# Both routings moved two and three rounds closer to their batch, first contexts loaded during the first experts

### What is the reference?

```python
x = x + causal_attention_16_heads(layernorm(x), ctx, ctx)                     # first attention
# first experts: 8 experts, 2 a token, chosen by distance to a centroid, hidden size 684
d2 = |xs|^2 + |centroid|^2 - 2 xs @ centroid.T ; dist = sqrt(max(d2, 1e-12))
w, sel = top_k(dist, 2) ; w = softmax(w)
x = x + sum_k w_k * ((silu(xs @ Wg + bg) * (xs @ W1 + b1)) @ W2 + b2)[sel_k]   # xs = layernorm(x)
# second attention: q, k, v from projections with biases, no softmax, no mask
score = q @ k.T / sqrt(16) ; x = x + (score @ v) @ Wo + bo                    # q from layernorm(x), k and v from ctx
# second experts: 16 experts, 4 a token, hidden size 128, and a shared expert
probs = softmax(xf @ gate_w.T) ; top_w = top_k(probs, 4) / their sum           # xf = layernorm(x)
x = x + sum_k top_w_k * ((silu(xf @ w1.T) * (xf @ w3.T)) @ w2.T)[k] + shared(xf)
```

### What does the change do?

First routing: out-normalisation, logits, distances, choose, prefix, place and scatter all come two rounds earlier. To that end the constants of the second normalisation are computed for two batches at a time instead of four. Second routing: normalisation out, its turning and the gate logits come one to two rounds earlier, row copies, choose, place and scatters three; `prefix` stands one round after `choose` and in mid-round, where it had stood in the same round, and `place` stands in mid-round too. `copies` has five buffers instead of four, the slot indices four. The first three contexts of the second attention are loaded in the first experts' phase, and its expert weights are loaded three rounds later. In the first experts' phase the output bias is waited for at its first addition and issued after the third tile's rows. Cut from the diff are further offsets of the same kind (9 becomes LAG = 7) and counts of loads (9 becomes 12).

```diff
@@ -170,9 +170,10 @@
     row_neg = sb("row_neg", [P, GROUPS, HPG])
     inv_sum = sb("inv_sum", [P, HEADS])
     ln1, ln2 = Named(), Named()
-    for ln, tag in ((ln1, "ln1"), (ln2, "ln2")):
-        ln.stat, ln.mv = sb(tag + "_stat", [P, 2, 6]), sb(tag + "_mv", [P, 2, MB, 2])
-        ln.v, ln.log, ln.r, ln.sq, ln.scale = (sb(f"{tag}_{n}", [P, 2, MB]) for n in ("v", "log", "r", "sq", "scale"))
+    for ln, tag, size in ((ln1, "ln1", (2, MB)), (ln2, "ln2", (4, 2))):
+        ln.ring, ln.group = size
+        ln.stat, ln.mv = sb(tag + "_stat", [P, 2, 6]), sb(tag + "_mv", [P, size[0], size[1], 2])
+        ln.v, ln.log, ln.r, ln.sq, ln.scale = (sb(f"{tag}_{n}", [P, size[0], size[1]]) for n in ("v", "log", "r", "sq", "scale"))
     x_sq = sb("x_sq", [P, 2, MB])
     cen_sq, cen_norm = sb("cen_sq", [P, CH, E0]), sb("cen_norm", [P, MB, E0])
     dist_sq, dist_log, dist_0, dist_tmp, dist_2 = (sb(f"dist_{n}", [P, MB, E0]) for n in ("sq", "log", "0", "tmp", "2"))
...
@@ -306,10 +307,10 @@
                 spread_keys(t + 2, 1)
             if 0 <= t + 1 < B:
                 spread_values(t + 1)
-            if 0 <= t - 7 < B:
-                prepare(t - 7)
-            if (t - 13) % MB < 2 and 0 <= (t - 13) // MB < MACROS:
-                m, half = (t - 13) // MB, (t - 13) % MB
+            if 0 <= t - 5 < B:
+                prepare(t - 5)
+            if (t - 11) % MB < 2 and 0 <= (t - 11) // MB < MACROS:
+                m, half = (t - 11) // MB, (t - 11) % MB
                 for b in range(MB * m + 2 * half, MB * m + 2 * half + 2):
                     scatter(b, 0)
                     scatter(b, 1)
...
@@ -377,16 +378,16 @@
                 m = t // MB + 1
                 act.wait_ge(var1_ready, m + 1)
                 root(ln1.v[:, m % 2, :], ln1.log[:, m % 2, :], ln1.r[:, m % 2, :], -0.5, rooted1)
-            if (t - 5) % MB == 0 and 0 <= (t - 5) // MB < MACROS:
-                m = (t - 5) // MB
+            if (t - 3) % 2 == 0 and 0 <= (t - 3) // 2 < B // 2:
+                m = (t - 3) // 2
                 act.wait_ge(var2_ready, m + 1)
-                root(ln2.v[:, m % 2, :], ln2.log[:, m % 2, :], ln2.r[:, m % 2, :], -0.5, rooted2)
-            if (t - 11) % MB == 0 and 0 <= (t - 11) // MB < MACROS:
-                m = (t - 11) // MB
+                root(ln2.v[:, m % 4, :], ln2.log[:, m % 4, :], ln2.r[:, m % 4, :], -0.5, rooted2)
+            if (t - 9) % MB == 0 and 0 <= (t - 9) // MB < MACROS:
+                m = (t - 9) // MB
                 act.wait_ge(dist_ready, m + 1)
                 root(dist_sq[:, :, :], dist_log[:, :, :], dist_0[:, :, :], 0.5, dist_rooted)
-            if (t - 12) % MB == 0 and 0 <= (t - 12) // MB < MACROS:
-                m = (t - 12) // MB
+            if (t - 10) % MB == 0 and 0 <= (t - 10) // MB < MACROS:
+                m = (t - 10) // MB
                 act.wait_ge(gap_ready, m + 1)
                 wait(act, slots_ready, m)
                 act.activation(gap_exp[:, :], gap[:, :], ACT.Exp, scale=0.5).then_inc(gap_exped, 1)
@@ -415,25 +416,25 @@
                 .then_inc(max_ready, 1)
 
         def stats(ln, x, b, done):
-            m, j = b // MB, b % MB
+            m, j = b // ln.group, b % ln.group
             wait(dve, done, b - 1)
             chain.link(dve.bn_stats(ln.stat[:, b % 2, :], x))
-            dve.bn_aggr(ln.mv[:, m % 2, j, :], ln.stat[:, b % 2, :]).then_inc(done, 1)
+            dve.bn_aggr(ln.mv[:, m % ln.ring, j, :], ln.stat[:, b % 2, :]).then_inc(done, 1)
 
         def variance(ln, m, done, ready):
-            dve.wait_ge(done, MB * m + MB)
-            dve.tensor_scalar(ln.v[:, m % 2, :], ln.mv[:, m % 2, :, 1:2].rearrange("p j o -> p (j o)"), EPS, None, ALU.add).then_inc(ready, 1)
+            dve.wait_ge(done, ln.group * (m + 1))
+            dve.tensor_scalar(ln.v[:, m % ln.ring, :], ln.mv[:, m % ln.ring, :, 1:2].rearrange("p j o -> p (j o)"), EPS, None, ALU.add).then_inc(ready, 1)
 
         def sharpen(ln, m, factor):
-            r, v, sq, scale = (a[:, m % 2, :] for a in (ln.r, ln.v, ln.sq, ln.scale))
+            r, v, sq, scale = (a[:, m % ln.ring, :] for a in (ln.r, ln.v, ln.sq, ln.scale))
             chain.link(dve.tensor_tensor(sq, r, r, ALU.mult))
             chain.link(dve.tensor_tensor(sq, sq, v, ALU.mult))
             chain.link(dve.tensor_scalar(sq, sq, -0.5 * factor, 1.5 * factor, ALU.mult, ALU.add))
             chain.link(dve.tensor_tensor(scale, sq, r, ALU.mult))
 
         def apply(ln, out, x, b, done):
-            m, j = b // MB, b % MB
-            dve.tensor_scalar(out, x, ln.mv[:, m % 2, j, 0:1], ln.scale[:, m % 2, j:j + 1], ALU.subtract, ALU.mult).then_inc(done, 1)
+            m, j = b // ln.group, b % ln.group
+            dve.tensor_scalar(out, x, ln.mv[:, m % ln.ring, j, 0:1], ln.scale[:, m % ln.ring, j:j + 1], ALU.subtract, ALU.mult).then_inc(done, 1)
 
         def stats_in(b):
             dve.wait_ge(x_got[b % 3], 16 * (b // 3) + 16)
@@ -522,25 +523,26 @@
                 sharpen(ln1, m, DK ** -0.5)
             if 0 <= t + 3 < B:
                 normalise_in(t + 3)
-            if (t - 6) % MB == 0 and 0 <= (t - 6) // MB < MACROS:
-                m = (t - 6) // MB
+            if (t - 4) % 2 == 0 and 0 <= (t - 4) // 2 < B // 2:
+                m = (t - 4) // 2
+                macro, j = m // 2, m % 2 * 2
                 dve.wait_ge(rooted2, m + 1)
                 sharpen(ln2, m, 1.0)
-                chain.link(dve.tensor_tensor(ln2.sq[:, m % 2, :], ln2.scale[:, m % 2, :], ln2.scale[:, m % 2, :], ALU.mult))
-                chain.link(dve.scalar_tensor_tensor(out=x_sq[:, m % 2, :], in0=ln2.sq[:, m % 2, :], scalar=float(DIM),
-                                                    in1=ln2.mv[:, m % 2, :, 1:2].rearrange("p j o -> p (j o)"), op0=ALU.mult, op1=ALU.mult))
-            if 0 <= t - 6 < B:
-                normalise_out(t - 6)
+                chain.link(dve.tensor_tensor(ln2.sq[:, m % 4, :], ln2.scale[:, m % 4, :], ln2.scale[:, m % 4, :], ALU.mult))
+                chain.link(dve.scalar_tensor_tensor(out=x_sq[:, macro % 2, j:j + 2], in0=ln2.sq[:, m % 4, :], scalar=float(DIM),
+                                                    in1=ln2.mv[:, m % 4, :, 1:2].rearrange("p j o -> p (j o)"), op0=ALU.mult, op1=ALU.mult))
+            if 0 <= t - 4 < B:
+                normalise_out(t - 4)
+            if (t - 9) % MB == 0 and 0 <= (t - 9) // MB < MACROS:
+                distances((t - 9) // MB)
+            if (t - 10) % MB == 0 and 0 <= (t - 10) // MB < MACROS:
+                choose((t - 10) // MB)
             if (t - 11) % MB == 0 and 0 <= (t - 11) // MB < MACROS:
-                distances((t - 11) // MB)
-            if (t - 12) % MB == 0 and 0 <= (t - 12) // MB < MACROS:
-                choose((t - 12) // MB)
-            if (t - 13) % MB == 0 and 0 <= (t - 13) // MB < MACROS:
-                place((t - 13) // MB)
+                place((t - 11) // MB)
             if 0 <= t - 2 < B:
                 stats_out(t - 2)
-                if (t - 5) % MB == 0:
-                    variance(ln2, (t - 5) // MB, stat2_done, var2_ready)
+                if (t - 3) % 2 == 0:
+                    variance(ln2, (t - 3) // 2, stat2_done, var2_ready)
             if 0 <= t + 7 < B:
                 stats_in(t + 7)
                 if (t + 4) % MB == 0:
...
@@ -616,19 +618,19 @@
                 pe.wait_ge(xn_ready, i + 1)
                 for k in range(CH):
                     last = pe.transpose(t_ps[1][:, k * P:(k + 1) * P], xn[:, i % 2, k * P:(k + 1) * P], K.ident[:, :])
-            if i >= 9:
-                pe.wait_ge(xs_ready, i - 8)
+            if i >= LAG:
+                pe.wait_ge(xs_ready, i - LAG + 1)
                 for k in range(CH):
-                    last = pe.transpose(t_ps[1][:, (CH + k) * P:(CH + k + 1) * P], xs[:, (i - 9) % XS, k * P:(k + 1) * P], K.ident[:, :])
+                    last = pe.transpose(t_ps[1][:, (CH + k) * P:(CH + k + 1) * P], xs[:, (i - LAG) % XS, k * P:(k + 1) * P], K.ident[:, :])
             last.then_inc(xq_done, 1)
 
         def logits(b):
             m, j = b // MB, b % MB
-            pe.wait_ge(xq_copied, b + 10)
+            pe.wait_ge(xq_copied, b + LAG + 1)
             wait(pe, lg_read, m)
             wait(pe, px_read, (b - 2) // MB)
             for k in range(CH):
-                last = pe.matmul(r_ps[:, j * E0:(j + 1) * E0], qx_t[:, (b + 9) % 2, CH + k, :], K.centroid_t[:, k, :],
+                last = pe.matmul(r_ps[:, j * E0:(j + 1) * E0], qx_t[:, (b + LAG) % 2, CH + k, :], K.centroid_t[:, k, :],
                                  start=(k == 0), stop=(k == CH - 1))
             last.then_inc(lg_done, 1)
 
...
@@ -665,10 +667,10 @@
             if 0 <= t < B:
                 turn_probs(t, 2)
                 values(t, 1)
-            if 0 <= t - 7 < B:
-                logits(t - 7)
-            if (t - 12) % MB == 0 and 0 <= (t - 12) // MB < MACROS:
-                prefix((t - 12) // MB)
+            if 0 <= t - 5 < B:
```

(118 more changed lines are left out.)

### What did one profiled run look like?

How to read it: one execution, slowest core, us unless ns; L and a number is a source line. 1 busy time by engine, 2 the same in 40 slices (tenths; PEclk the granted TensorE clock), 3 DMA queues, 4 the chain that set the end, 5 groups by cost and what they waited for, 6 DMA issues and landing times. The chain is left out here.

```text
span 1531.2 us, 33969 instructions
## 1 busy us (share of the span) xinstructions
PE 1322.6 (86%) x9028; PEld 1065.7 (70%) x9059; DVE 772.0 (50%) x2736; ACT 647.8 (42%) x2005; POOL 601.3 (39%) x805
## 2 busy tenths in 40 slices
PE   6888888843999999999999979989971499999976
PEld 2444444433999999999999965766660388888765
DVE  5656777650333333333333337777762155555568
ACT  5877788721222222222222213546562134334344
POOL 3335666652111111111111110056667355555678
PEclk9999999955999999999999999989985699999989
DMA  4223333226777877777777735345423455555487
GB/s 127 78 85 96 109 108 92 85 79 192 246 247 229 258 225 222 226 226 229 231 229 232 225 108 159 106 138 166 148 77 125 127 160 160 156 163 154 138 285 275
DMA packets 203959, 257.28 MB, mean 168 GB/s; under 512 B 108560, under 2 KB 172176, under 8 KB 194128
## 3 DMA queue, kind: packets, MB, share of 16 engines
q1 hardware_dynamic: 182608, 200.06, 42.9%
q0 software_dynamic: 19488, 53.34, 9.7%
q10 hardware_dynamic: 1680, 1.71, 0.4%
HBM read 197.50 MB, written 63.56 MB: 170 GB/s over the span
## 5 line engine op out<-in xcount | busy, mean ns | idle before, releaser
L799 POOL DMA_INDIRECT y_dram<-e_y,e_index x71 | 69.3, 976 | 454.6 <-DVE e_y L844 441.4
L886 PE MATMUL e_y_ps<-down_sb,e_hidden 128*128 x852 | 195.5, 379 | 0.0
L821 ACT ACTIVATE e_gate<-e_gate_ps,streamed_sb 128x128 f32<-128x128 f32 x284 | 80.9, 368 | 261.8 <-PE e_gate_ps L877 254.5
L1021 POOL DMA_INDIRECT rows_dram<-l_copies,l_slot_i x128 | 126.8, 991 | 152.4 <-DVE weights_sb L1209 117.4
L1374 POOL DMA_INDIRECT y_dram<-e_y,e_index x143 | 137.1, 959 | 117.4 <-DVE e_index L1403 109.1
L837 DVE SCALAR_TENSOR_TENSOR e_hidden<-e_up_ps,streamed_sb,e_gate 128x128 f32<-128x128 f32 x284 | 80.0, 344 | 195.4 <-PE e_up_ps L877 195.4
L877 PE MATMUL e_gate_ps<-e_rows_t,streamed_sb 128*128 128x128 f32 x1136 | 140.2, 277 | 37.7 <-DVE e_rows_t L849 37.7
L886 PEld LDWEIGHTS e_y_ps<-down_sb,e_hidden 128*128 128x128 f32 x852 | 156.4, 190 | 18.4
L877 PEld LDWEIGHTS e_gate_ps<-e_rows_t,streamed_sb 128*128 128x128 f32 x1136 | 139.3, 194 | 41.8 <-issue 36.2
L1448 PE MATMUL e_gu_ps<-gate_up_sb,e_rows_t 128*128 x572 | 152.5, 390 | 0.7 <-DVE e_hidden L1408 0.4
L337 ACT ACTIVATE probs_sb<-s_ps,row_neg_sb 128x128 f32<-128x128 f32 x512 | 149.3, 407 | 3.4 <-DVE row_neg_sb L414 3.3
(11 more groups left out here) (199 smaller groups left out, 2404.9 us busy)
## 6 DMA issues: line engine op xcount, KB each, us to landing
streamed_sb<-gate_up SPq DMA_DIRECT2D x71, 1393.5 KB, 11.7
e_rows<-rows_dram SPq DMA_DIRECT2D x143, 128.5 KB
c_y_in<-y_dram SPq DMA_DIRECT2D x32, 512.0 KB
e_rows<-rows_dram SPq DMA_DIRECT2D x560, 16.0 KB
l_y_in<-y_dram SPq DMA_DIRECT2D x32, 256.0 KB
down_sb<-down SPq DMA_DIRECT2D x32, 192.0 KB
x_in_sb<-x SPq DMA_DIRECT2D x32, 128.0 KB
ctx_t_sb<-ctx_t SPq DMA_DIRECT2D x32, 128.0 KB
```

What stands on the lines that cost most here:

```text
L799: pool.indirect_dma_start(out=D.y0, out_offset=at_rows(index[:, t % RB, :]), in_=y[:, t % YB, :], in_offset=None).then_inc(y_out[t % YB], 16)
L821: last = act.activation(gate[:, t % 2, c, :], gate_ps[:, c, :], ACT.Silu, bias=bias(t, c, slice(0, P)))
L886: last = pe.matmul(y_ps[t % 2][:, :], hidden[:, t % 2, c, :], W.down[:, bass.ds(e, 1), c, :].squeeze(1), start=(c == 0), stop=(c == NCH - 1))
L1021: pool.indirect_dma_start(out=D.rows1, out_offset=at_rows(slot_i[:, m % 2, j, k:k + 1]), in_=copies[:, b % XC, k, :], in_offset=None).then ...
```

### How long did it take before?

| | |
|---|---|
| median of three runs | 1532.74 us |
| profiled execution | 1533.06 us, span 1531.2 us |
| PE / PEld busy | 1322.6 us (86%) / 1065.7 us (70%) |
| DVE / ACT / POOL busy | 772.0 / 647.8 / 601.3 us |
| L1021 POOL scatters, second routing | x128, 126.8 us, 991 ns each |
| idle before them, most of it for DVE weights_sb L1209 | 152.4 us, of it 117.4 us |

### Did it help?

Run time went down by 2.3%.

The changed kernel takes 1496.42 us (median of 4 runs, 1495.8 to 1498.65) against 1532.41 us of the kernel before on the same chip: a ratio of 0.9768, 95% interval 0.9752 to 0.9784. The forecast was 1495 us.

The account below looks back on a forecast made before the run. GpSimd's row scatters were taken to bound the end of both routing phases, other engines' rounds deciding before that when slots exist. 1532.7 - 10 (first routing) - 1 (first experts) - 27 (second routing) gives about 1495 us, range 1481 to 1511.

Parts of the forecast that it names:

- the largest term: Second routing: rows placed earlier shorten the phase; sum -30 us, of which 27 us were kept.
- the three terms: First routing -10 us, first experts -1 us, second routing -27 us.
- The end is the sixth macro's placing plus 63 us: Second routing: GpSimd scatters without a gap after the sixth macro is placed, 62.8 us, so that placing sets the end.
- Three rounds earlier, 16 us: Second routing: the sixth macro's placing comes three rounds of 5 to 7 us earlier, 16 us.
- contexts in place, 4 us: Second routing: first contexts already loaded where TensorE waited 10.4 us, most of it hidden by VectorE's start; 4 us.
- TensorE's stand, 2 us for each of five macros, 10 us: Second routing: TensorE's waits of about 1.9 us for chosen experts vanish with prefix a round after choose; 10 us.
- First routing, 10 us: First routing: two rounds earlier, the sixth macro's eight scatters fall into attention's last rounds; about 12 us gained, net 10.
- The 2 us taken back for the constants in pairs: First routing: paired normalisation constants add a VectorE chain, about 1.2 us in four rounds, partly on the path; 2 us lost.
- First experts, 1 us: First experts: rows ready some 3 us sooner without the bias wait, but only 1 us gained.
- the third tile's weights would probably hold TensorE: First experts: the third tile's weights leave no earlier and would probably hold TensorE despite rows some 3 us sooner.
- The other side: Attention and routing rounds: VectorE's mid-round prefix wait and 0.6 us longer attention rounds outweigh the gain; 1542 us; slower: 0.05.

### Why was the prediction right, and which of its steps were not?

The forecast was 1495 us, the measured time 1496.4. The total is right, and the mechanism of the largest term, the placing of rows in the second routing, is right too. But none of the three terms has its size: one was nearly nothing, one had the wrong sign, and the largest was 11 us too small. That the total came within 2 us is luck.

**The main cause.** Second attention and routing became 38.3 us shorter (293.5 to 255.2 us), more than the whole gain of 36 us. In this phase GpSimd writes the rows of eight macros, 21.4 us for each, and the phase ends when it is through. It got its first slots 69.7 us into the phase instead of 86.6, and waited 11.2 us for the later ones instead of 32.4. The first part comes from routing three rounds earlier, the second from a spacing in which TensorE no longer stands for VectorE: a macro's rounds take 24.2 us instead of 29.1. The whole change with only the spacing put back to the old one took 1520.5 us; the kernel before with the new spacing alone, gate logits included, 1519.1 us; with neither it is 1532.4 and with both 1496.4. Each part alone gives 12 to 13 us and the two together 36. There are two limits, late slots and slow rounds: with only the old spacing back the first slots came 19.9 us earlier than before the change and the waits between macros grew by 7.4 us; with the new spacing alone the waits fell by 18.2 us, the first slots came 5.7 us later, and from the fifth macro on GpSimd was its own limit.

**"The end is the sixth macro's placing plus 63 us": right.** The stretch behind that placing was 62.8 us before and is 63.1 us now. Reading the last wait of the engine that ends the phase, and asking what moves it, gave the direction and most of the size.

**Three rounds earlier, 16 us, and contexts in place, 4 us: about right.** The first slots came 16.9 us earlier where 20 were counted; with the old spacing put back, and so with placing at the start of a round again, they came 19.9 us earlier. The two parts were not run apart. With the contexts in place TensorE's first matmul stood 0.9 us into the phase instead of 5.6, but its next group was held 3.48 us for VectorE and came 2.1 us earlier, so the contexts gave about 2 of these us, by an estimate from these rows, and the lag the rest.

**TensorE's stand, 2 us for each of five macros, 10 us: mis-sized.** The stand was 3.0 us a macro (1.9 at the prefix, 1.1 at the logits), and what followed was not counted: behind the stands the granted clock was at its lower level, 0.50 in a window of 2 us, and averaged 0.90 to 0.92 over a macro, so that the same matmuls took 2.1 us longer. Together 4.9 us a macro. GpSimd's waits between macros fell by 21.1 us, twice the term. The prediction had itself named as much idle time around the 1.9 us and still counted 2 us. It had also credited only half of the edit: moving the prefix a round behind the choice is not enough. With that (and placing in mid-round) alone, in the kernel before, the time was 1525.3 us and TensorE stood 1.1 and 1.75 us at the gate logits instead, which fall into the rounds in which VectorE copies the last macro's logits and reads its slots. The change works because it moves the logits by two rounds and the choice by three.

**First routing, 10 us: wrong.** It gave 1.15 us, which is within the scatter of 1.6 us between runs that share the code of this phase. The prediction summed the scatters left for GpSimd and took the phase to end with them. The last scatter did start 3.7 us earlier (353.44 to 349.73), but the close of the phase hangs on a chain of the last batch: its residual, its normalisation, the last placing, the tile tables, then two weight loads of 1.39 MB for the next phase, which were issued at 343.5 before and at 344.8 now. That chain has two rounds less, and it starts later, since in GpSimd's program the sixth macro's scatters now stand ahead of the last batch's residual: it was added at 316.74 and is added at 320.97. With four of these scatters put behind it the next phase began 1.9 us earlier (1 to 2 us against the runs with the same first routing). That it is those weight loads that hold the barrier is argued from the order of times, not shown by a run; their issue cannot be all of it, for the next phase began 17.2 us after it before and 14.8 us after it now. The 2 us taken back for the constants in pairs came about right: the last attention output but one was normalised at 308.9 to 309.7 us in three runs with the old code and at 310.7 to 311.5 in five with the new, though no run tells the pairs from the other moves in this phase.

**First experts, 1 us: wrong in sign.** The step "the third tile's weights would probably hold TensorE" was right and too mild. TensorE's first matmul came at 366.54 instead of 371.28 us, 4.7 us earlier, and more than that was lost: it waited 2.14 us at the third tile and 3.98 us at the seventh, worked at a lower clock after each, and the phase took 3.7 us more, so that it ended 2.5 us later than before. With the bias waited for as before, the phase took 2.5 us less and the kernel the same time (1495.7 us); the rest of the loss stays open. The weights of both tiles leave when SP's queue comes to them (376.5 and 412.2 us; 377.7 and 411.3 before): they do not follow TensorE's earlier start.

Against the forecast the first routing came out 9 us worse (1 us gained where 10 were counted), the first experts 5 us worse (4 lost where 1 was to be gained), and the second routing 11 us better (38 where 27 were counted, the 10 of the stand grown by the clock). The total was hit because these errors happen to cancel nearly.

**The other side**, a VectorE that waits in mid-round for the prefix and attention rounds stretched by the paired constants, did not come, and its 1542 us were given without a sum. The first attention ended about 2 us later over its 32 batches, not 0.6 us a round: from 100 to 300 us TensorE is equally busy in both kernels (179 us), though VectorE's busy time rose from 142.7 to 160.3 us there. In the second routing a macro's rounds became shorter.

### What carries over to other kernels?

Where two engines hand work to each other through one bank, as TensorE and VectorE here, look for a round between writing and reading on both sides; move one step alone and the wait can turn up at the next step that shares the bank. Price a stand of TensorE at its length plus the matmuls done at the lower clock behind it, here 3.0 plus 2.1 us, and look at the granted clock before counting the second part: with stands of 2.8 to 2.9 us a macro split over two rounds it was 0.92, 0.96 and 1.00 in three macros. When a phase has two limits in a row (when the first work is ready, how fast more comes), a single cure can show a fraction of its worth, here a third. And before crediting an earlier start, find the transfer that the engine will meet next: if its time is set by the issuing queue, as here, the start is spent waiting.

### What did the runs show that was not expected?

An earlier start of an engine lengthened its phase here: with TensorE's first matmul of the first experts at 366.54 us (7.0 us into the phase) the phase took 555.7 us, with it at 369.38 us (10.5 us in) 553.2 us, as the early one waits twice and spends, by an estimate from the rows of the two tiles' matmuls, about 3 us more on the same matmuls at the lower clock.

GpSimd's scatters of the second routing show 0.96 to 1.15 us in the rows, and most start 1.26 to 1.37 us apart, so the spacing is what the sums here use. The Trainium skill, "Perfetto Trace Analysis", section "GPSIMD Engine Instruction", gives the same advice: "time them by the start-to-start spacing of consecutive instructions". The rows agree: the page adds the 128 scatters up to 126.9 us, while GpSimd needed 21.4 us for each of eight macros, 171 us with the stamps between them.
